# Three groups of loads, a later place for the quantised feed-forward weights, and a new order of steps

## The edit

The first sequence, the key and query projections and the other small inputs of the first steps are loaded first (the sequence and nine counted loads), then the value projection and its taps (two), then, behind the clearing of their place, the feed-forward weights with Wo, Wg and the norm weight (eight). Each engine waits for each group where it first uses it. The scaling of Wo, the quantisation of the feed-forward weights and their transposes move to just ahead of step FU of batch 0, behind the scores (GR) of that batch. In the order of steps, the transposition of the normalised input (XN, XNr) moves to the end of the iteration ahead (offset 2 where it was 1), one value transposition (VT 3) moves from the end of an iteration to the start of the next (offset 0), and most other steps change places within the iteration. The steps and the arithmetic of each are the same.

```diff
--- before.py
+++ after.py
@@ -24,7 +24,8 @@
 PIECES = 8
 TURNED = 3
...
-WEIGHTS_FROM, WEIGHTS_TO = ("ZBr", 0), ("QKt", 2)
+WEIGHTS_AT = ("FU", 0)
+NW_FIRST, NW_LATE = 9, 8
@@ -50,45 +51,45 @@
 ORDER = (
-    ("XN", 0, 1), ("XNr", 0, 1), ("QK", 0, 1), ("VPs", 4, 0), ("ZB", 0, 1), ("VT", 2, 0), ("VP", 0, 1),
-    ("ZBr", 0, 1), ("STORE", 0, 0), ("VPs", 5, 0), ("QKr", 0, 1), ("ZBe", 0, 1), ("QK", 1, 1), ("QK", 2, 1),
-    ("QKr", 1, 1), ("QKt", 0, 1), ("QKr", 2, 1), ("VP", 1, 1), ("VTr", 2, 0), ("QK", 3, 1), ("QK", 4, 1),
-    ("QKr", 3, 1), ("ZBg", 0, 1), ("QKt", 1, 1), ("QKr", 4, 1), ("GC", 0, 1), ("GCr", 0, 1), ("TSTORE", 0, 0),
-    ("QKs", 0, 1), ("VPr", 0, 1), ("DDg", 0, 1), ("QKt", 2, 1), ("QKs", 1, 1), ("QT", 0, 1), ("QKt", 3, 1),
...
-    ("VPr", 2, 1), ("DDr", 0, 1), ("DD", 1, 1), ("DDr", 1, 1), ("VPt", 2, 1), ("DD", 2, 1), ("MY", 0, 0),
-    ("MY", 1, 0), ("MY", 2, 0), ("MYr", 0, 0), ("FETCH", 0, 0), ("MZ", 0, 0), ("DDg", 3, 1), ("QN", 1, 1),
-    ("DDr", 2, 1), ("QKr", 5, 1), ("MYr", 1, 0), ("MZr", 0, 0), ("VPt", 0, 1), ("LN", 0, 2), ("DD", 3, 1),
...
-    ("SO", 11, 0), ("OG", 0, 0), ("MZ2r", 2, 0), ("GP", 1, 0), ("SE", 11, 0), ("LANEP", 0, 1), ("SQ", 12, 0),
-    ("VP", 3, 1), ("GPr", 1, 0), ("HQ", 1, 1), ("VT", 0, 1), ("SE", 12, 0), ("SO", 12, 0), ("KTr", 0, 1),
-    ("LANEP", 1, 1), ("OT", 0, 0), ("LANEP", 2, 1), ("SE", 13, 0), ("SO", 13, 0), ("SQ", 13, 0), ("OG", 1, 0),
-    ("KT", 1, 1), ("VPr", 3, 1), ("SE", 14, 0), ("SQ", 14, 0), ("SO", 14, 0), ("VPt", 3, 1), ("VPr", 4, 1),
-    ("VP", 4, 1), ("OT", 1, 0), ("SQ", 15, 0), ("VTr", 0, 1), ("OS", 1, 0), ("SE", 15, 0), ("SO", 15, 0),
-    ("GP", 2, 0), ("OTr", 0, 0), ("GPr", 2, 0), ("KTr", 1, 1), ("OTr", 1, 0), ("SO", 16, 0), ("SE", 16, 0),
-    ("VT", 1, 1), ("VPs", 3, 1), ("LANEP", 3, 1), ("VPt", 4, 1), ("SQ", 16, 0), ("GP", 3, 0), ("SO", 17, 0),
-    ("SE", 17, 0), ("VP", 5, 1), ("HQ", 2, 1), ("SE", 18, 0), ("SQ", 17, 0), ("YO", 0, 0), ("SQ", 18, 0),
-    ("SO", 18, 0), ("OG", 2, 0), ("WO", 0, 0), ("OS", 2, 0), ("VTr", 1, 1), ("LANEP", 4, 1), ("OSQ", 0, 0),
-    ("GP", 4, 0), ("GPr", 3, 0), ("OT", 2, 0), ("OG", 3, 0), ("GP", 5, 0), ("VPr", 5, 1), ("OTr", 2, 0),
-    ("LANEP", 5, 1), ("WO", 1, 0), ("HQ", 3, 1), ("VT", 3, 1), ("OT", 3, 0), ("GPr", 4, 0), ("WO", 2, 0),
-    ("OG", 4, 0), ("OT", 4, 0), ("GPr", 5, 0), ("VTr", 3, 1), ("OTr", 3, 0), ("LANEP", 6, 1), ("HT", 0, 1),
-    ("OG", 5, 0), ("WO", 3, 0), ("OTr", 4, 0), ("OT", 5, 0), ("HT", 1, 1), ("OTr", 5, 0), ("WO", 4, 0),
-    ("WO", 5, 0), ("HTr", 0, 1), ("LANEP", 7, 1), ("HTr", 1, 1), ("VPt", 5, 1), ("YOr", 0, 0),
+    ("QK", 0, 1), ("VT", 3, 0), ("ZB", 0, 1), ("VPs", 4, 0), ("VTr", 3, 0), ("STORE", 0, 0), ("QK", 1, 1),
+    ("QK", 2, 1), ("QKr", 0, 1), ("VT", 2, 0), ("ZBr", 0, 1), ("VPs", 5, 0), ("ZBe", 0, 1), ("QKt", 0, 1),
+    ("QK", 3, 1), ("ZBg", 0, 1), ("QKr", 1, 1), ("DDg", 0, 1), ("VTr", 2, 0), ("VP", 0, 1), ("VT", 5, 0),
+    ("QKt", 1, 1), ("QKr", 2, 1), ("QKr", 3, 1), ("GC", 0, 1), ("TSTORE", 0, 0), ("VT", 4, 0), ("DDg", 1, 1),
+    ("QKt", 2, 1), ("GCr", 0, 1), ("QKs", 0, 1), ("VP", 1, 1), ("VPr", 0, 1), ("QKs", 1, 1), ("QKt", 3, 1),
...
+    ("MZr", 1, 0), ("GR", 1, 1), ("QN", 3, 1), ("GRr", 2, 1), ("SSr", 1, 1), ("MYr", 2, 0), ("GR", 2, 1),
+    ("GRr", 3, 1), ("MX", 1, 0), ("DDg", 4, 1), ("QT", 4, 1), ("DDg", 5, 1), ("CJ", 1, 1), ("MZ2r", 0, 0),
+    ("QT", 5, 1), ("QTr", 4, 1), ("SE", 3, 0), ("GRr", 4, 1), ("DD", 4, 1), ("LN", 0, 2), ("XQ0", 0, 1),
+    ("XQ0", 1, 1), ("MY2r", 1, 0), ("QTr", 5, 1), ("QN", 4, 1), ("DDr", 4, 1), ("GRr", 5, 1), ("QN", 5, 1),
...
+    ("HQ", 0, 1), ("SE", 11, 0), ("SO", 11, 0), ("GPr", 0, 0), ("OS", 0, 0), ("GP", 1, 0), ("GPr", 1, 0),
+    ("SE", 12, 0), ("SO", 12, 0), ("SQ", 12, 0), ("VPs", 2, 1), ("HQ", 1, 1), ("KT", 0, 1), ("SE", 13, 0),
+    ("SQ", 13, 0), ("SO", 13, 0), ("GP", 2, 0), ("GPr", 2, 0), ("OG", 0, 0), ("SE", 14, 0), ("SQ", 14, 0),
+    ("KTr", 0, 1), ("SO", 14, 0), ("OG", 1, 0), ("SQ", 15, 0), ("VPr", 4, 1), ("XR", 0, 0), ("VPs", 3, 1),
+    ("VP", 4, 1), ("LANEP", 2, 1), ("SO", 15, 0), ("SE", 15, 0), ("OS", 1, 0), ("OT", 0, 0), ("OT", 1, 0),
+    ("SE", 16, 0), ("VPt", 4, 1), ("SO", 16, 0), ("SQ", 16, 0), ("GP", 3, 0), ("OG", 2, 0), ("KT", 1, 1),
+    ("SO", 17, 0), ("SQ", 17, 0), ("HQ", 2, 1), ("GPr", 3, 0), ("OTr", 0, 0), ("VP", 5, 1), ("SE", 17, 0),
+    ("OTr", 1, 0), ("GP", 4, 0), ("SO", 18, 0), ("LANEP", 3, 1), ("SQ", 18, 0), ("SE", 18, 0), ("OS", 2, 0),
+    ("YO", 0, 0), ("OSQ", 0, 0), ("OG", 3, 0), ("GPr", 4, 0), ("WO", 0, 0), ("OT", 2, 0), ("KTr", 1, 1),
+    ("LANEP", 4, 1), ("LANEP", 5, 1), ("GP", 5, 0), ("OT", 3, 0), ("HQ", 3, 1), ("WO", 1, 0), ("VPr", 5, 1),
+    ("GPr", 5, 0), ("OG", 4, 0), ("OTr", 2, 0), ("HT", 0, 1), ("OTr", 3, 0), ("OT", 4, 0), ("VT", 0, 1),
+    ("HTr", 0, 1), ("OG", 5, 0), ("WO", 2, 0), ("XN", 0, 2), ("OT", 5, 0), ("WO", 3, 0), ("VPt", 5, 1),
+    ("HT", 1, 1), ("OTr", 4, 0), ("VT", 1, 1), ("LANEP", 6, 1), ("HTr", 1, 1), ("OTr", 5, 0), ("XNr", 0, 2),
+    ("VTr", 0, 1), ("VTr", 1, 1), ("WO", 4, 0), ("WO", 5, 0), ("LANEP", 7, 1), ("YOr", 0, 0),
 )
@@ -252,7 +253,9 @@
 
         ring_full = [sem(f"ring_full{b}") for b in range(NRING)]
         ring_read = [sem(f"ring_read{b}") for b in range(NRING)]
-        s_wload = sem("weights_loaded")
+        s_wload = sem("projections_loaded")
+        s_wval = sem("value_weights_loaded")
+        s_wlate = sem("late_weights_loaded")
         s_setp = sem("pool_setup")
         s_ids = sem("lane_identities")
         s_cleared = sem("banks_cleared")
@@ -444,34 +447,34 @@
         @block.sync
         def _(sp):
             with nc.allow_non_contiguous_dma(reason="weights are laid out once"):
+                sp.dma_start(xin[:, :, :], x_v[0]).then_inc(s_x, 16)
                 sp.dma_start(wqk[:, 0, :], Wk).then_inc(s_wload, 16)
                 sp.dma_start(wqk[:, 1, :], Wq).then_inc(s_wload, 16)
-                sp.dma_start(wv[:, :], Wv).then_inc(s_wload, 16)
+                sp.dma_start(wzb[:, 0:NH], Wgk).then_inc(s_wload, 16)
+                sp.dma_start(wzb[:, NH:2 * NH], Wb).then_inc(s_wload, 16)
                 for n, c in enumerate((conv_k, conv_q)):
                     sp.dma_start(ckq[:, n, :, :], c.rearrange("(p c) t -> c p t", c=P)).then_inc(s_wload, 16)
-                sp.dma_start(cvv[:, :, :], conv_v.rearrange("(h c) t -> c h t", c=P)).then_inc(s_wload, 16)
-                sp.dma_start(wg[:, :], Wg).then_inc(s_wload, 16)
-                sp.dma_start(wo[:, :, :], Wo.rearrange("(h d) n -> d h n", d=P)).then_inc(s_wload, 16)
-                sp.dma_start(wzb[:, 0:NH], Wgk).then_inc(s_wload, 16)
-                sp.dma_start(wzb[:, NH:2 * NH], Wb).then_inc(s_wload, 16)
                 sp.dma_start(zbias[:, 0:NH], dt_bias.partition_broadcast(P)).then_inc(s_wload, 16)
                 sp.dma_start(zbias[:, NH:2 * NH], b_b.partition_broadcast(P)).then_inc(s_wload, 16)
                 sp.dma_start(negA[:, :], A_log.partition_broadcast(P)).then_inc(s_wload, 16)
-                sp.dma_start(gw[:, :], gnorm.unsqueeze(1)).then_inc(s_wload, 16)
+                sp.dma_start(wv[:, :], Wv).then_inc(s_wval, 16)
+                sp.dma_start(cvv[:, :, :], conv_v.rearrange("(h c) t -> c h t", c=P)).then_inc(s_wval, 16)
 
                 sp.wait_ge(s_setp, 1)
                 hsf = hs[:, :, :].rearrange("p t i -> p (t i)")
                 for n, w in enumerate((w_gate, w_up)):
                     dst = wraw[:, 3 * n:3 * n + 3, :]
-                    sp.dma_start(dst[:, 0:2, :], w[0:2 * P, :].rearrange("(c p) k -> p c k", p=P)).then_inc(s_wload, 16)
-                    sp.dma_start(dst[0:I - 2 * P, 2, :], w[2 * P:I, :]).then_inc(s_wload, 16)
-                sp.dma_start(hsf[:, 0:I], w_down).then_inc(s_wload, 16)
+                    sp.dma_start(dst[:, 0:2, :], w[0:2 * P, :].rearrange("(c p) k -> p c k", p=P)).then_inc(s_wlate, 16)
+                    sp.dma_start(dst[0:I - 2 * P, 2, :], w[2 * P:I, :]).then_inc(s_wlate, 16)
+                sp.dma_start(hsf[:, 0:I], w_down).then_inc(s_wlate, 16)
+                sp.dma_start(gw[:, :], gnorm.unsqueeze(1)).then_inc(s_wlate, 16)
+                sp.dma_start(wo[:, :, :], Wo.rearrange("(h d) n -> d h n", d=P)).then_inc(s_wlate, 16)
+                sp.dma_start(wg[:, :], Wg).then_inc(s_wlate, 16)
 
             def iteration(it):
                 for kind, a, i in of(it):
-                    if kind == "LN":
-                        if not zero(i):
-                            sp.wait_ge(s_xn, i)
+                    if kind == "LN" and not zero(i):
+                        sp.wait_ge(s_xn, i)
                         sp.dma_start(xin[:, :, :], x_v[i]).then_inc(s_x, 16)
                     if kind == "XR":
                         if not zero(i):
@@ -636,7 +639,7 @@
 
         @block.scalar
         def _(act):
-            act.wait_ge(s_wload, 16 * 19)
+            act.wait_ge(s_wload, 16 * NW_FIRST)
             nc.scalar.activation(negA[:, :], negA[:, :], ACT.Exp).then_inc(s_seta, 1)
```

(58 more changed lines are left out.)

## What the kernel has to compute

```python
def fp4_quant_dequant(x):                      # blocks of 16 along the last axis
    scale = jnp.maximum(jnp.max(jnp.abs(xb), axis=-1, keepdims=True) / 6.0, 1e-12)
    idx = jnp.searchsorted(_MID, jnp.abs(xb / scale))
    return (_GRID[idx] * jnp.sign(xb / scale) * scale).reshape(shape)

q = silu(conv(xn @ Wq, conv_q)); k = silu(conv(xn @ Wk, conv_k)); v = silu(conv(xn @ Wv, conv_v))
gk = -jnp.exp(A_log) * softplus(xn @ Wgk + dt_bias)
beta = sigmoid(xn @ Wb + b_b)
q, k = l2norm(q) * SCALE, l2norm(k)
def step(S, inp):
    S = S * jnp.exp(gt)
    delta = (vt - kt @ S) * bt
    S = S + outer(kt, delta)
    return S, qt @ S
attn = (rmsnorm(o) * g_norm_weight * silu(xn @ Wg)) @ Wo
ffn = fp4_linear(silu(fp4_linear(xn, w_gate)) * fp4_linear(xn, w_up), w_down)
out = x + attn + ffn
```

## The kernel as it stood

| | before |
|---|---|
| median of 3 runs | 3115.01 us (3111.84 to 3118.43) |
| profiled execution | 3109.63 us, its span 3107.9 us |
| mean granted TensorE clock | 0.931 |
| TensorE matmul busy | 2683.1 us, 86% |
| VectorE busy | 2498.6 us, 80% |
| ScalarE busy | 2210.9 us, 71% |
| GpSimd busy | 1621.8 us, 52% |

### One profiled run, no edit

The page is one execution under the profiler, slowest core; times in us unless marked ns, Lnnn a source line. Parts: engine busy times, 40 slices in busy tenths (PEclk is TensorE's granted clock), DMA queues, the critical chain, the costliest instruction groups (busy, mean ns, idle before and its releaser), DMA issues. The chain is left out here.

```text
span 3107.9 us, 84227 instructions
## 1 busy us (share of the span) xinstructions
PE 2683.1 (86%) x25361; PEld 2160.6 (70%) x25487; DVE 2498.6 (80%) x7140; ACT 2210.9 (71%) x6626; POOL 1621.8 (52%) x2418
## 2 busy tenths in 40 slices
PE   4699988888988898988889888899888989889986
PEld 2477777777767677776777767677676767767775
DVE  6788888878878787887878878788787878888872
ACT  3577777767777776776767767677676767777774
POOL 1565545655535565455554546555465654555651
PEclk8799999989999899998999989999899999999997
DMA  1110111110111110111101111101111111111111
GB/s 52 32 32 15 33 34 32 28 36 16 31 36 27 34 32 17 33 35 26 35 24 24 35 26 35 36 14 33 36 25 36 25 24 34 35 26 35 25 22 22
DMA packets 319515, 92.14 MB, mean 30 GB/s; under 512 B 283056, under 2 KB 310000, under 8 KB 318960
## 3 DMA queue, kind: packets, MB, share of 16 engines
q1 hardware_dynamic: 318960, 85.59, 13.2%
HBM read 46.76 MB, written 38.80 MB: 28 GB/s over the span
## 5 line engine op out<-in xcount | busy, mean ns | idle before, releaser
L611 POOL TENSOR_TENSOR laneA<-laneA,laneT 96x30 f32<-96x30 f32 (+14 forms) x960 | 518.8, 540 | 75.2
L608 POOL TENSOR_TENSOR laneT<-laneA 96x30 f32<-96x30 f32 (+14 forms) x960 | 494.5, 515 | 70.4
L911 DVE SCALAR_TENSOR_TENSOR vc<-ring,cvv,vc 128x255 f32<-128x255 f32 (+2 forms) x1152 | 463.8, 472 | 22.3 <-ACT vc L713 22.0
L911 DVE SCALAR_TENSOR_TENSOR KQ<-ring,ckq,KQ 128x255 f32<-128x255 f32 (+2 forms) x1152 | 460.0, 472 | 16.5 <-DVE nabs L943 6.5
L622 POOL TENSOR_TENSOR rO<-ov,mhalf 128x8 f32<-128x8 f32 x96 | 159.6, 1662 | 377.3 <-DVE ov L1060 371.7
L1004 DVE SCALAR_TENSOR_TENSOR UP<-ring,cj,gm 128x256 f32<-128x256 f32 x768 | 315.4, 475 | 44.6 <-PE ring L1190 39.0
L595 POOL TENSOR_TENSOR sqk<-sse,phalf 128x8 f32<-128x8 f32 x96 | 157.1, 1636 | 350.5 <-DVE sse L978 350.5
L808 ACT ACTIVATE junk<-V 128x128 f32<-128x128 f32 x768 | 230.3, 305 | 77.7 <-DVE V L1055 64.7
L1190 PE MATMUL ring<-KQ 64*128 64x256 f32 x768 | 238.2, 453 | 54.8 <-DVE KQ L911 41.3
L773 ACT ACTIVATE eps<-bank_e 128x128 f32<-128x128 f32 x384 | 105.8, 276 | 225.8 <-PE bank_e L1326 184.6
L589 POOL TENSOR_TENSOR gm<-g,mle 128x512 f32<-128x512 f32 x192 | 197.7, 1048 | 128.6 <-DVE UP L1004 72.4
(11 more groups left out here) (164 smaller groups left out, 7953.5 us busy)
## 6 DMA issues: line engine op xcount, KB each, us to landing
to_lanes<-UP SPq DMA_DIRECT2D x128, 96.0 KB, 2.8
laneA<-to_lanes SPq DMA_DIRECT2D x32, 384.0 KB, 3.2
from_lanes<-laneA SPq DMA_DIRECT2D x32, 384.0 KB, 3.0
UP<-from_lanes SPq DMA_DIRECT2D x128, 96.0 KB, 3.1
turned_lanes<-laneX SPq DMA_DIRECT2D x32, 288.0 KB
N<-turned_lanes SPq DMA_DIRECT2D x96, 96.0 KB, 2.7
xin<-_attn_hidden_states_dram SPq DMA_DIRECT2D x32, 128.0 KB, 2.9
xres<-_attn_hidden_states_dram SPq DMA_DIRECT2D x32, 128.0 KB, 2.7
```

What stands on the lines that cost most here:

```text
L608: link(nc.gpsimd.tensor_tensor(t, A[:, 0:m, j:j + 1].broadcast_to([LANES, m, n]), A[:, j:j + 1, j + 1:BLK].broadcast_to([LANES, m, n]), AL ...
L611: link(nc.gpsimd.tensor_tensor(w, w, t, ALU.add))
L911: ins = nc.vector.scalar_tensor_tensor(acc[:, n, s:T], src[:, n * T:n * T + T - s], wt(n)[:, TAPS - 1 - s:TAPS - s], acc[:, n, s:T], ALU.m ...
```

## Measured

The edit saved 1.7% of the run time.

The kernel after took 3065.34 us (median; 3054.66 to 3074.42) against 3116.72 us before (3111.84 to 3123.48). The ratio is 0.9832, with a 95% interval of 0.98 to 0.9864: 51 us less, clear of the noise and under 2%. That is inside the forecast range of 3040 to 3118 us and 17 us under the 3082 us of the likeliest case.

A forecast was written before the change was run, and what follows sets the result against it. The prediction took the kernel to be held mostly by TensorE (86% busy), VectorE behind at 80%, with the start waiting for all weights. It summed 3115 - 18 (start) - 15 (middle) = 3082 us, between 3040 and 3118 us.

The forecast's parts named there:

- the likeliest case: Whole kernel: 18 us less at the start and 15 us less in the middle, giving 3082 us.
- the waits at the turn pass on to the next first instruction: Loop turn: TensorE's 34.6 us in six waits without a releaser were expected to pass to the next first instruction.
- the start gives back 18 us: Start: reordered loads begin first work 8 us earlier; 10 of the quantisation's 13 us hide behind the scores.
- XN an iteration earlier gives 15 us: Middle: transposed input made an iteration earlier spares TensorE's wait for ScalarE's copy, 0.5 us each, 15 us over 31 iterations.
- The rival: Every iteration: new order adds one 2.4 us wait, 75 us over 31 iterations, about 3157 us; chance of slower 0.13.

## Afterwards

### Why the time came out inside the range, and what really made it

**The main cause, which the prediction did not have.** The iterations run in a loop of two a turn, with 12 jumps back. The change moved the first instruction of TensorE's loop by one place, from 7118 to 7119 of its compiled program, because its code ahead of the loop has another length. That took one of two stops for instructions out of each jump back. Two runs show it. The kernel before with nothing but ten idle semaphore increments ahead of TensorE's loop (place 7127, nine places on) took 3062.8 us, 53 us less than before, against 51 us for the whole change. The changed kernel without one redundant wait, which puts its loop back to 7118, took 3094.9 us, 29.6 us more than the change's 3065.3. TensorE's wait at the jump was 5.8 us before, 2.9 after, 2.7 with the idle increments and 6.1 with the one wait less.

Ten programs agree on where the limit lies. (q8 is the queue of 16 KB instruction packets; XN is the transposition of the normalised input, which the change moves from the head of an iteration to the end of the one ahead; "start" is the change's loads and quantisation, "order" its order of steps.)

| first instruction of the loop | kernel | q8 packets | stops at the jump |
|---|---|---|---|
| 7108 | order alone | 245 | one, and one behind the first four matmuls |
| 7115 | after, XN back at the head | 245 | one, and one between the two transpositions of XN |
| 7118 | before | 245 | two in a row, 5.8 us |
| 7118 | after, one wait less | 245 | two in a row, 6.1 us |
| 7119 | after | 233 | one, 2.9 us |
| 7123 | before, XN moved alone | 233 | one, 2.7 us |
| 7127 | before, order alone, and after with XN back, each with idle increments | 233 | one, 2.7 to 3.0 us |
| 7128 | start alone | 233 | one, 2.7 us |

The traces show what each stop waits for. In all ten kernels TensorE's first instruction behind the jump begins 1.4 to 1.7 us behind the end of a 16 KB packet on q8, and a second packet follows. In the four kernels of 245 packets TensorE stops again before it lands and goes on 1.3 to 1.5 us behind its end, in each of the 12 turns; in the six others it works on through it. Between the two stops it executes 11 instructions with the loop at 7108 (10 in one turn), 4 at 7115 and 1 at 7118. So all four stop in front of place 7119, where a new piece of 16 KB begins. A jump that lands ahead of it fetches a piece that is nearly used up and soon stops for the next; a jump that lands on it or behind it stops once. The four kernels of the first kind fetch one packet more a turn, which makes their twelve. That TensorE waits for these packets is read from their times and their number; the profile names no releaser for the stop. The Trainium skill, on its page "Advanced Engine Details and Errata", section "ISA Cache", puts a cache line at 16 KB or 256 instructions; the packets of 16 KB here agree with it, and no run here shows the number of lines.

**The step "the waits at the turn pass on to the next first instruction" failed.** The prediction saw 34.6 us in six waits without a releaser at the jump, expected them to pass unchanged to the instruction that now stands first, and counted nothing for them. They halved, to 17.2 us in six. Each turn also gives back clock: in the kernel before with the ten idle increments the time from one output to the next across a jump fell by 4.0 us (98.82 to 94.80 us) where the wait fell by 3.1 us. The granted clock of the first 12 us of work behind the jump rose from 0.74 to 0.83 of full speed there, as less of it ran at 1.2 GHz. The Trainium skill, on its page "TensorE: Matmul & The Clock Gate", section "HAM oscillation — how this bites in real kernels", tells that idle gaps in a loop are followed by matmuls at the lower clock; the traces agree, with a granted clock of 0.50 behind the 5.8 us gap.

**The step "the start gives back 18 us" was met at the first output, by luck.** The prediction added 8 us for the loads and 10 us for the quantisation moved behind the scores. The first output copy came at 193.0 us for 210.7, 17.7 us earlier, and at 191 to 197 us in all kernels with the new start against 211 to 215 us in those without. Its terms were not right: VectorE began at 6.3 us and not at 11, so the loads gave 12.7 us and not 8; the first load into GpSimd's lanes came 27.7 us earlier, so the quantisation and the rest of the start gave 15 us more up to there; and 10 us were then given back. How much of the 18 us reaches the end stays open. With the order of before and the loop beyond 7119 in both, the new start took 3059.1 us against 3062.8, 4 us less, inside the spread of their executions. With the new order it was 3065.3 against 3093.1, 28 us, but that second kernel spread over 31 us. With the loop at 7118 in both, the change took 3094.9 us against 3115, 20 us less.

**The step "XN an iteration earlier gives 15 us" came near when XN was moved alone and was lost in the change.** The prediction counted 0.5 us in each of 31 iterations for the transposed input made an iteration earlier. Moved alone in the order of before, it took 3053.1 us (3044.57 to 3063.15) against 3062.8 for the kernel before with the ten idle increments (3054.94 to 3068.1), 10 us less with ranges that overlap; put back in the changed kernel (with the second stop taken out) it cost 3078.4 against 3065.3, 13 us. But the prediction counted the rest of the new order as zero, and it costs: with the new start and XN at the head of the iteration in both, and the loop at 7127 and 7128, the new order took 3078.4 us and the old one 3059.1 us, 19 us more. So the two parts of the order nearly cancel: with the new start in both and the loop at 7119 and 7128, the change took 3065.3 us and the old order 3059.1. In the change's profile the periods without a jump are 90.5 us for 90.2 before, and between 1000 and 2000 us TensorE waits 27.0 us in 11 for VectorE's filter of the keys at a value transposition and 18.4 us in ten for VectorE at a decay matmul, waits that it did not have. That these are the 19 us is not shown.

**The rival.** The prediction's way to the other side was one more wait of 2.4 us in every iteration from the new order, 75 us in all and about 3157 us. It may have come in part (those 19 us), far from its 75 us.

So the forecast of 3082 us came within 17 us of the result by luck: its gain in the loop was counted for XN, and what came there was the stop at the jump. Of the 51 us the place of the loop made between 30 us (what moving it back cost) and 53 us (what moving it alone won); these two do not agree, so the parts do not simply add, and the new start and order together were worth 20 us with the loop at 7118 (3094.9 against 3115) and nothing (3065.3 against 3062.8) with it at 7119 and beyond.

### What to carry to other kernels

A wait of the first instruction behind a loop's jump that has no releaser is not a fixed cost: put a few idle instructions ahead of the loop on that engine (here they moved the first output by 0.3 us) and compare, count the instruction queue's packets in the microseconds around the jump, and do so too before crediting a change of a few per cent to its steps, when it changes the length of an engine's program ahead of the loop. A second stop can hide between two neighbouring instructions, or be put down to another engine. Read the gain of a reordering from the periods of the iterations, those with the jump and those without it apart, and not from the sum.

### What the hardware showed that was not expected

- Ten increments of a semaphore that nobody waits for made a kernel of 3116 us 1.8% faster (ratio 0.9824, 0.9797 to 0.985), and one redundant wait less made another 1% slower.
- The lower clock behind the jump does not begin at the same moment in every turn, and the turns of one execution split by it. In the changed kernel the first four projections behind the jump took 2.07 us in 7 of 12 turns and 1.13 to 1.16 us in 5, each after a stop of about 2.9 us:

```profile
1020.86 2.07 PE L1178 MATMUL ring<-xnT,wqk 128*128 128x256 f32 x4 [3.04 <-issue]
```

```profile
2145.39 1.13 PE L1178 MATMUL ring<-xnT,wqk 128*128 128x256 f32 x4 [2.78 <-issue]
```

  The periods of these turns were 97.2 to 99.1 us and 93.4 to 93.9 us. In the long turns the granted clock had fallen to 0.50 in the stop, 0.2 to 0.6 us ahead of the first projection; in the short ones it fell to 0.50 too, but 1.0 to 8.6 us behind it. A delay of about 1 us at the head stands against 4 us at the end of the iteration, and what makes the rest was not found. One thing that differs is in VectorE's timeline of the first kind, where an instruction of 24 elements that takes 0.18 us elsewhere took 1.80 us, to the end of GpSimd's copy of the lanes, and 1.80 to 1.91 us in 5 of the 7 long turns:

```profile
1027.67 1.80 DVE L955 SCALAR_TENSOR_TENSOR sp<-z,lz 128x24 f32<-128x24 f32 x1
```

  In the five short turns it ran before that copy began and took 0.17 to 0.27 us. In the other two long turns it took 0.18 us and they were as long (97.3 and 99.1 us), so it is not what makes a turn long. What sets the clock in one turn and not in the other was not tried.
